# Attention stage: key weights folded into the projection, low parts and key copies moved to GpSimd, one query copy placed between two exponentials

**Profiler page.** How to read it: one execution, slowest core, us unless ns; L and a number is a source line. 1 busy time by engine, 2 the same in 40 slices (tenths; PEclk the granted TensorE clock), 3 DMA queues, 4 the chain that set the end, 5 groups by cost and what they waited for, 6 DMA issues and landing times.

```text
span 116.5 us, 2338 instructions; the slowest of 8 cores (115.5 to 116.5 us)
## 1 busy us (share of the span) xinstructions
PE 105.6 (91%) x819; PEld 90.5 (78%) x819; DVE 80.2 (69%) x231; ACT 80.5 (69%) x180; POOL 43.2 (37%) x62
## 2 busy tenths in 40 slices
PE   0289999999999999999998997999989999999992
PEld 0167877975899999999853666866649999999991
DVE  2645179878378548999737899860674895697781
ACT  2630968566879999998355886777187987777720
POOL 6289019999004889999000041444000000000000
PEclk9999999999999999999999999999999999999999
DMA  1998016877371092000000000000000001700001
GB/s 48 141 231 304 14 25 205 247 226 204 60 253 49 3 271 94 0 8 0 0 0 0 3 0 6 0 0 0 6 0 0 0 3 61 307 0 0 0 0 45
DMA packets 2939, 8.20 MB, mean 70 GB/s; under 512 B 592, under 2 KB 1008, under 8 KB 2928
## 3 DMA queue, kind: packets, MB, share of 16 engines
q1 hardware_dynamic: 2624, 7.80, 22.9%
q10 hardware_dynamic: 304, 0.27, 1.4%
HBM read 7.91 MB, written 0.15 MB: 69 GB/s over the span
## 4 chain that ended last, share of the span: by engine, by line
PE 70%; DVE 13%; ACT 7%; DMA 4%; issue 2%; DVEq 1%; ACTq 1%
PE PS L841 8%; PE PS L875 8%; PE PS L846 7%; PE PS L877 7%; PE PS L842 7%; PE PS L876 7%; DMA front_s<-front_w 4%; PE PS L691 3%; PE PS L1042 3%; PE PS L1014 2%; PE PS L673 2%; DVE k_z L1391 1%; DVE neg_max L1411 1%; PE PS L711 1%; ACT L459 1%
## 5 line engine op out<-in xcount | busy, mean ns | idle before, releaser
L1256 DVE TENSOR_TENSOR h_lo<-PS,h_hi 128x512 fp32r<-128x512 f32 x34 | 23.2, 686 | 10.0 <-ACT PS L544 9.7
L346 POOL TENSOR_TENSOR w_lo<-raw,w_hi 128x512 fp32r<-128x512 f32 x18 | 23.1, 1314 | 13.8 <-ACT w_hi L471 13.8
L543 ACT ACTIVATE h_hi<-PS 128x512 fp32r<-128x512 f32 (+1 forms) x38 | 22.2, 584 | 5.0 <-PE PS L846 4.9
L841 PE MATMUL PS<-XH,w_hi 128*128 128x256 f32 x72 | 20.5, 286 | 0.4 <-DVE XH L1248 0.4
L544 ACT ACTIVATE PS<-PS 128x512 f32<-128x512 f32 x34 | 20.7, 608 | 0.0
L875 PE MATMUL PS<-h_hi,w_hi 128*128 128x256 f32 x72 | 20.4, 284 | 0.0
L846 PE MATMUL PS<-XL,w_hi 128*128 128x256 f32 x72 | 20.4, 283 | 0.0
L877 PE MATMUL PS<-h_lo,w_hi 128*128 128x256 f32 x72 | 20.2, 281 | 0.0
L876 PE MATMUL PS<-h_hi,w_lo 128*128 128x256 f32 x72 | 20.2, 281 | 0.0
L842 PE MATMUL PS<-XH,w_lo 128*128 128x256 f32 x72 | 20.1, 281 | 0.0
L841 PEld LDWEIGHTS PS<-XH,w_hi 128*128 128x128 f32 x72 | 13.6, 189 | 0.8 <-DVE XH L1248 0.7
(11 more groups left out here) (225 smaller groups left out, 206.2 us busy)
## 6 DMA issues: line engine op xcount, KB each, us to landing
raw<-moe_w SPq DMA_DIRECT2D x9, 512.0 KB, 4.5
gates_b<-gates_d SPq DMA_DIRECT2D x2, 768.0 KB, 5.9
mamba_s<-mamba_w SPq DMA_DIRECT2D x1, 662.0 KB, 6.5
gates_b<-gates_d SPq DMA_DIRECT2D x2, 256.0 KB, 4.3
front_s<-front_w SPq DMA_DIRECT2D x1, 131.0 KB, 3.8
front_s<-front_w ACTq DMA_DIRECT2D x1, 131.0 KB, 4.7
X<-x SPq DMA_DIRECT2D x1, 64.0 KB, 2.2
X<-x ACTq DMA_DIRECT2D x1, 64.0 KB, 2.5
```

The costliest lines, as they stand in the source:

```text
L346: pool.tensor_tensor(w_lo[:, k, part, :], raw[:, k, part, :], w_hi[:, k, part, :].bitcast(F32), ALU.subtract).then_inc(s_w_lo, 1)
L543: act.activation(h_hi[:, n % RING, cols], PS[:, n % RING, cols], ACT.Silu)
L841: pe.matmul(o, hi, XH[:, :], start=True, stop=False)
L1256: dve.tensor_tensor(h_lo[:, n % RING, cols], whole(n, cols), h_hi[:, n % RING, cols].bitcast(F32), ALU.subtract).then_inc(m_lo[m], 1)
```

**Timings so far.**

| | us |
|---|---|
| median of 3 runs | 118.05 (117.95 to 118.73) |
| the profiled execution's own time | 118.33 |
| its span, slowest core (core 7) | 116.5 (cores 115.5 to 116.5) |
| busy PE / DVE / ACT / GpSimd (POOL) | 105.6 / 80.2 / 80.5 / 43.2 |
| chain that ended last | PE 70%, DVE 13%, ACT 7%, DMA 4% |
| granted TensorE clock | 0.998 to 1.000 on all cores |

**Reference program.**

```python
x = x + mamba(layernorm(x))
x = x + ffn(layernorm(x))
x = x + attention(layernorm(x))
x = x + ffn(layernorm(x))

def attention(x):                      # H = 16 heads of HD = 8, T = 256
    xh = x.reshape(b, t, H, HD).transpose(0, 2, 1, 3)
    q_c_norm = rms_norm(xh @ W_DQ.T @ W_UQ.T, q_norm_w)
    q = concatenate([q_c_norm, q_c_norm @ W_QR.T])
    kv = xh @ W_DKV.T @ W_UKV.T
    k_c, v_c = kv[..., :HD], kv[..., HD:]
    k = concatenate([rms_norm(k_c, k_norm_w), xh @ W_KR.T])
    scores = q @ k.T * HD ** -0.5 + causal
    return merge_heads(softmax(scores) @ v_c @ W_O.T)
```

**Patch.** The key's norm weight (row_k) is multiplied into a fifth section of the projection weights on GpSimd, and DVE reads the weighted key from there in place of its own product. GpSimd takes the low parts of the queries of both halves and of the keys of half 1, and the k_z copies of heads 2 and 3 in groups 1 and 2 (of group 3 it copies all four heads, as before). ACT first copies the upper partitions of group 1's turned keys to k_t for it. DVE keeps the k_z copies of heads 2 and 3 of group 0 and now makes them ahead of the scaling of half 1. On ACT the copy of the next group's queries stands between the wide and the narrow exponential.

```diff
@@ -111,7 +111,7 @@
-        w_all = sb("w_all", [P, NSEC, HG, HD])
+        w_all = sb("w_all", [P, NSEC + 1, HG, HD])
...
 
         sq = sb("sq", [P, TILES, 2 * HG * HD], stack=attn)
         ss = sb("ss", [P, TILES, 2, HG], stack=attn)
-        kw = sb("kw", [P, TILES, HG, HD], stack=attn)
         k1 = sb("k1", [P, TILES, HG, HD], stack=attn)
         k2 = sb("k2", [P, TILES, HG, HD], stack=attn)
         q1 = sb("q1", [P, TILES, HG, HD], stack=attn)
@@ -179,7 +178,7 @@
         v_pad = sb("v_pad", [P, TILES, HG, SLOT], stack=attn)
         q_t = sb("q_t", [P, 2, NG, T], F32R, stack=attn)
         k_z = sb("k_z", [P, NG, HG, T], F32R, stack=attn)
-        k_t = sb("k_t", [P, 2, T], stack=attn)
+        k_t = sb("k_t", [P, NG, T], stack=attn)
         neg_max = sb("neg_max", [P, NG, C, HG], stack=attn)
         probs = sb("probs", [P, 3, HG, DEC], stack=attn)
         o_t = sb("o_t", [P, NG, T], stack=attn)
...
@@ -280,7 +279,7 @@
 
 
         def projected(bank, n):
-            return PS[:, bank:bank + n, :].rearrange("p i (c n) -> p (i c) n", c=C)[:, :, 0:NSEC * HG * HD]
+            return PS[:, bank:bank + n, :].rearrange("p i (c n) -> p (i c) n", c=C)[:, :, 0:(NSEC + 1) * HG * HD]
 
         def section(b, s):
             n = HG * HD
@@ -402,10 +401,13 @@
             def attention_weights():
                 pool.wait_ge(s_wrep, 1)
                 pool.wait_ge(s_head_in, 2)
-                pool.tensor_tensor(w_all[:, :, :, :], wa_rep[:, :].rearrange("p (s e) -> p s e", s=NSEC).unsqueeze(2)
+                pool.tensor_tensor(w_all[:, 0:NSEC, :, :], wa_rep[:, :].rearrange("p (s e) -> p s e", s=NSEC).unsqueeze(2)
                                    .broadcast_to((P, NSEC, HG, HD)),
                                    head_in[:, 0:HG].unsqueeze(1).unsqueeze(3).broadcast_to((P, NSEC, HG, HD)),
                                    ALU.mult).then_inc(s_wall, 1)
+                pool.wait_ge(s_wall, 1)
+                pool.wait_ge(s_rowk, 1)
+                pool.tensor_tensor(w_all[:, NSEC, :, :], w_all[:, 1, :, :], row_k[:, :, :], ALU.mult).then_inc(s_wall, 1)
 
             def attention_pads():
 
@@ -418,13 +420,21 @@
                 pool.memset(k_pad[:, :, :, 3 * HD:3 * HD + 2], 1.0).then_inc(s_pads, 1)
                 pool.memset(v_pad[:, :, :, HD:HD + 1], 1.0).then_inc(s_pads, 1)
 
-            def late_keys():
-
-                pool.wait_ge(s_pads, 6)
-                pool.wait_ge(s_kt, 1)
-                for j in range(HG):
+            def key_low(b):
+                pool.wait_ge(s_khi, b + 1)
+                pool.tensor_tensor(slots(k_pad, b, 2, 1).bitcast(F32R), wide(k2, b, 1), slots(k_pad, b, 0, 1),
+                                   ALU.subtract).then_inc(s_klo, 1)
+
+            def query_low(b):
+                pool.wait_ge(s_qhi, b + 1)
+                pool.tensor_tensor(slots(q_pad, b, 1, 1).bitcast(F32R), wide(q1, b, 1), slots(q_pad, b, 0, 1),
+                                   ALU.subtract).then_inc(s_qlo, 1)
+
+            def keys_apart(g, heads_):
+
+                for j in heads_:
                     lanes = slice(SLOT * j, SLOT * (j + 1))
-                    pool.tensor_copy(k_z[lanes, NG - 1, j, :], k_t[lanes, 1, :]).then_inc(s_kz_p, 1)
+                    pool.tensor_copy(k_z[lanes, g, j, :], k_t[lanes, g, :]).then_inc(s_kz_p, 1)
 
             def hide_future(g):
 
@@ -446,9 +456,18 @@
                 if k == NE - 1:
                     attention_weights()
             attention_pads()
-            late_keys()
-
-            pool.wait_ge(s_kz_p, HG)
+            pool.wait_ge(s_pads, 6)
+            query_low(0)
+            key_low(1)
+            query_low(1)
+            pool.wait_ge(s_qlo, 2)
+            pool.wait_ge(s_kt1, 1)
+            keys_apart(1, (2, 3))
+            pool.wait_ge(s_kt, 1)
+            keys_apart(2, (2, 3))
+            keys_apart(3, range(HG))
+
+            pool.wait_ge(s_kz_p, 8)
             for g in range(NG - 1):
                 hide_future(g)
 
@@ -625,23 +644,24 @@
                 root(1)
                 turned_keys(0)
                 turned_queries(0)
+                turned_keys(1)
                 key_high(1)
+                query_high(1)
                 value_columns(1)
-                query_high(1)
-                turned_keys(1)
+                act.wait_ge(s_kz_d, 2)
+                act.copy(k_t[P // 2:P, 1, :], PS[P // 2:P, 4, T:2 * T]).then_inc(s_kt1, 1)
                 turned_queries(1)
                 act.wait_ge(s_kt_ps, 2)
-                act.copy(k_t[:, :, :], PS[:, 5, :].rearrange("p (g t) -> p g t", g=2)).then_inc(s_kt, 1)
+                act.copy(k_t[:, 2:NG, :], PS[:, 5, :].rearrange("p (g t) -> p g t", g=2)).then_inc(s_kt, 1)
                 act.wait_ge(s_qt_ps, 2)
                 act.copy(q_t[:, 0, 2:NG, :], PS[:, 3, :].rearrange("p (g t) -> p g t", g=2)).then_inc(s_qt, 1)
                 act.wait_ge(s_kt, 1)
-                for j in range(HG):
+                for j in range(HG // 2):
                     lanes = slice(SLOT * j, SLOT * (j + 1))
-                    act.copy(k_z[lanes, 2, j, :], k_t[lanes, 0, :]).then_inc(s_kz_a, 1)
+                    act.copy(k_z[lanes, 2, j, :], k_t[lanes, 2, :]).then_inc(s_kz_a, 1)
+                queries_out(0)
 
                 for g in range(NG):
-                    if g < NG - 1:
-                        queries_out(g)
                     if g >= 2:
                         values_out(g - 2)
                     wide_, narrow = e_banks(g)
@@ -651,6 +671,8 @@
                     act.wait_ge(s_e_ps, 2 * g + 1)
                     act.activation(probs[:, g % 3, :, 0:T], PS[:, wide_:wide_ + 2, :].rearrange("p k (j t) -> p (k j) t", j=2),
                                    ACT.Exp).then_inc(s_exp, 1)
+                    if g + 1 < NG - 1:
+                        queries_out(g + 1)
                     act.wait_ge(s_e_ps, 2 * g + 2)
                     act.activation(probs[:, g % 3, :, T:DEC], PS[:, narrow, :].rearrange("p (j t) -> p j t", j=HG),
                                    ACT.Exp).then_inc(s_exp, 1)
@@ -926,14 +948,14 @@
                 for c in range(C):
                     pe.wait_ge(s_xn, C * 2 + c + 1)
                     pe.transpose(turned[:, c, :], xn[:, c, :], eye).then_inc(s_xa_ps, 1)
-                pe.wait_ge(s_wall, 1)
+                pe.wait_ge(s_wall, 2)
 
                 for half in range(2):
                     for c in range(C):
                         pe.wait_ge(s_xat, c + 1)
                         for i in (2 * half, 2 * half + 1):
                             strip = slice(i * SLOT, (i + 1) * SLOT)
-                            mm = pe.matmul(PS[:, i, c * 2 * P:c * 2 * P + NSEC * HG * HD], xa_t[strip, rows(c)],
+                            mm = pe.matmul(PS[:, i, c * 2 * P:c * 2 * P + (NSEC + 1) * HG * HD], xa_t[strip, rows(c)],
                                            w_all[strip, :, :, :].rearrange("p s j e -> p (s j e)"), start=True, stop=True)
                     mm.then_inc(s_qkvm_ps, 1)
                 keep_clock(11, 5)
@@ -969,13 +991,17 @@
                 def first_maxima(g):
 
                     narrow = m_banks(g)[1]
-                    if g < 2:
-                        pe.wait_ge(s_kz_a, HG // 2 * (g + 1))
-                        pe.wait_ge(s_kz_d, HG // 2 * (g + 1))
+                    if g == 0:
+                        pe.wait_ge(s_kz_a, 2)
+                        pe.wait_ge(s_kz_d, 2)
+                    elif g == 1:
+                        pe.wait_ge(s_kz_a, 4)
+                        pe.wait_ge(s_kz_p, 2)
                     elif g == 2:
-                        pe.wait_ge(s_kz_a, 2 * HG)
+                        pe.wait_ge(s_kz_a, 6)
+                        pe.wait_ge(s_kz_p, 4)
                     else:
-                        pe.wait_ge(s_kz_p, HG)
+                        pe.wait_ge(s_kz_p, 8)
                     pe.wait_ge(s_qt, min(g, 2) + 1)
                     pe.matmul(PS[:, narrow, :].rearrange("p (j t) -> p j t", j=HG), q_t[:, 0, g, 0:P], k_z[:, g, :, 0:P],
                               start=False, stop=True).then_inc(s_m_ps, 1)
@@ -1045,7 +1071,7 @@
 
 
                 def turn_keys(half):
-                    pe.wait_ge(s_klo, half + 1)
+                    pe.wait_ge((s_klo_d, s_klo)[half], 1)
                     turn_pad(k_pad, 4 + half, 0, 2 * half)
                     turn_pad(k_pad, 4 + half, T, 2 * half + 1).then_inc(s_kt_ps, 1)
 
@@ -1347,13 +1373,6 @@
 
             def attn_dve():
                 normalise(2)
-                dve.wait_ge(s_rowk, 1)
-
-                def weigh_keys(b):
-
-                    dve.wait_ge(s_sq, b + 1)
-                    dve.tensor_tensor(part(kw, b), section(b, 1), row_k[:, :, :].unsqueeze(1).broadcast_to((P, 4, HG, HD)),
-                                      ALU.mult).then_inc(s_kw, 1)
 
                 def mean_squares(b):
                     dve.wait_ge(s_sq, b + 1)
@@ -1365,9 +1384,8 @@
```

(28 more changed lines are left out.)

**Effect.** Run time went down by 0.74%.

The kernel takes 117.95 us after the change (median of 20 runs, 117.25 to 118.82). The kernel before takes 118.81 us (median of 20 runs). The ratio is 0.9926, with a 95% interval of 0.9903 to 0.9949. So it is faster by 0.7%; the medians lie 0.86 us apart. Executions in which the cores of one die showed a lower granted clock (0.83 to 0.93) took 127.7 to 128.4 us and are in no ratio and no mean of this document.

A forecast was written before the change was run, and what follows sets the result against it. DVE's queue was taken to set the pace in attention's first half, with PE the bound behind. Terms of +0.1, -0.3 and -0.1 sum to -0.3 us, giving 117.75 us, with 8 chances in 10 for 117.1 to 118.5.

The forecast's parts named there:

- The projection's added columns: Attention's projection: a quarter more columns, half of it ahead of the first squares, costs +0.1 us.
- DVE's first reduction of group 0's scores: Attention, group 0: with less work on DVE, the reduction starts when the scores are there, up to 1.0 us sooner.
- Most of that lead is lost again behind it: Half 1's keys come about 1 us later, group 1's scores about 0.5; PE reaches the second reduction's release 0.3 sooner.
- The copy of the next group's queries moved between the two exponentials: ACT in attention: the query copy moves ahead of the narrow exponential, then waits for PE's turning; gain about 0.1 us.
- The lead at PE is handed on whole: Attention's end: the summed gain of 0.3 us is all handed on, since PE is the bound behind.
- the forecast's other terms: Attention without the query copy's move: +0.1 us for the projection's columns and -0.3 us at PE.
- The chance of 0.83: Whole kernel: chance given to a time within 1% of before; faster by over 1% had 0.12, slower 0.05.

**Why the prediction was right in its range and wrong in its cause.**

The forecast was 117.75 us within 117.1 to 118.5, from a gain of 0.3 us in attention. The measured 117.95 us lies in the range, but it was measured against 118.81 and not 118.05: the forecast ratio would have been 0.9975, and the measured interval of 0.9903 to 0.9949 leaves that out. That the range held is in part luck: the kernel before turned out 0.76 us slower than its first three runs, the change gained more than forecast, and the two nearly cancel. The account behind the forecast missed the larger part of the gain.

**Main cause.** The kernel got faster mainly because a longer weight tile moved the MoE's tiles, and with them its matmul operands, by 128 bytes in each partition. PE then takes 1400 ns for the twelve matmuls of a hidden unit of the second MoE instead of 1424. The second MoE takes 0.35 us less and the first 0.23 us less, of 0.77 us in all stages behind Mamba. With nothing but the MoE's tiles moved by an unused tile, the kernel before took 1400 ns a unit, its mean core was 0.48 us faster (of 0.76 for the whole change), and it ran at a ratio of 0.9968 (0.9939 to 0.9997). The changed kernel with them moved back took 1424 ns a unit on six cores and 1440 on two, and ran at 0.9991 (0.9955 to 1.0027). One whole time does not fit: with all tiles behind the weights moved by the same 128 bytes, the kernel before took 1400 ns a unit and its mean core was 0.47 us faster, but its slowest core was not, and the ratio was 1.0024 (0.9991 to 1.0057). So the cause is shown by the stages and by the mean of the cores. For the slowest core, which the metric counts, the runs agree less well, and the reason stays open.

**The step that failed: the list of what the change moves.** The prediction counted work and waits of the attention stage and took the MoE as given, at a gain of nothing. It did not list that a tile grew in the middle of the layout. Nothing in the page before says that the MoE's matmuls are slower than they could be; the step of 1424 against 1400 ns shows only beside another layout.

**The projection's added columns, forecast at +0.1 us.** Right: ACT's first squares of queries and keys start 0.10 us later behind the layer's normalisation (2.12 against 2.03 us).

**DVE's first reduction of group 0's scores, forecast up to 1.0 us sooner.** The mechanism was right, the size too small: it is 1.28 us sooner, because group 0's scores themselves come 0.33 us earlier. DVE copies group 0's keys as soon as PE has turned them, where it first scaled half 1 before. That lead was missed.

**Most of that lead is lost again behind it, as forecast.** The mechanism was right: the keys of half 1 come 1.2 us later (about 1 forecast), GpSimd's subtraction for the low part of those keys takes 0.46 us (0.4 forecast), group 1's scores come 0.58 us later (0.5 forecast). What is left at PE was sized too small: it reaches group 2's mask 0.62 us and the first group's transposed scores 0.48 us sooner, where 0.3 was forecast.

**The copy of the next group's queries moved between the two exponentials, forecast at -0.1 us.** Wrong in sign. It does bring the next groups' transposed scores 0.05 to 0.08 us forward. But it pushes the narrow exponential back, and with it GpSimd's select (its clearing of the future), until that select lies on DVE's copy of the negative maximum. That copy grows from 0.17 to 0.56 us and holds up the last group. With the query copy put back behind the exponential the attention stage of the changed kernel took 25.83 us instead of 26.02; with it moved alone in the kernel before, 26.40 instead of 26.22. The Trainium skill, in "SBUF — State Buffer", section "Who interferes with whom", says that GpSimd and a VectorE copy in a two-port mode take turns at a shared pair of ports, and the later one is blocked until the first has finished. The traces agree: the copy ends within 0.03 us of the select's end. No run shows in which mode the copy ran.

**The lead at PE is handed on whole, since PE is the bound behind: so the forecast.** Wrong for the last group. The lead at PE is 0.48, 0.46 and 0.44 us for the first three groups' transposed scores and 0.19 us for the last one, which waits for DVE's maximum. The last one sets what the stage hands on: 0.19 us. Without the moved copy it is 0.39 us (26.22 to 25.83), where the forecast's other terms add up to 0.2. So the 0.19 us of the stage, against 0.3 forecast, is a lead sized too small less a cost taken for a gain.

The chance of 0.83 on a time within 1% of before fits the measured 0.7%, though more than half of that gain came from elsewhere.

**What to carry to other kernels.**

When a stage whose code did not change gets faster or slower, compare the addresses of its operands before looking for a cause in the schedule: one unused tile in front of them, put in or taken out, tests it. Cut the traces at a landmark of each layer on every core; here the attention stage came out within 0.02 us in all kernels with the same attention code, where the whole time of the slowest core spreads by over 1 us. And before work is moved past another on ACT, follow what the delayed one releases on GpSimd, and what DVE copies at that moment.

**What was not expected of the hardware.**

- The same matmuls at the same granted clock (1.00) follow one another every 116.7 ns on average (1400 / 12) or every 118.7 ns (1424 / 12), by where the MoE's tiles lie: 128 bytes further on in the partition is the faster place, and 1024 bytes further on is like the first. In the faster place every core of all five runs takes 1399 to 1401 ns a unit in the second MoE, some with gaps of 116 and 117 ns alone, the others with gaps from 113 to 120. In the slower place the gaps go from 115 to 123, and on two cores of one run all are 120 ns (1440 a unit). Whether the reads of PE, the writes of ACT and DVE into the same tiles, both, or another tile of the MoE that moved along makes the difference was not isolated, and no other distances were tried.
- The first MoE gains 0.23 us by it though most of its units take about 1510 ns in both kernels. Its units start at the same times within 0.02 us up to the last three (22.72 us into the stage in both); only those come sooner (23.93 and 25.35 before, 23.77 and 25.17 after).
- DVE's copy of 8 elements per partition took 0.56 us instead of 0.17 when GpSimd's select had begun 0.10 us ahead of it. Where the copy began 0.61 us behind the select, some 0.02 us ahead of its end, it took 0.17 us.
